# Adding the residual with accumulating transfers instead of on VectorE

### Which function is being tuned?

```python
x = L0_attn_x
xn = _layernorm(x, axis=-1)
x = x + attn(xn) + ffn(xn)
# attn: z = sigmoid(xn Wz + bz); h = scan(1 - z, z * (xn Wh + bh)); sigmoid(h Wg + bg) * h
# ffn:  square(relu(xn Ws1)) Ws2, plus experts whose weight is 1 after truncation (hardly ever taken)
```

### What does the change do?

In all tiles but the last, VectorE no longer adds `x_q`. GpSimd issues four transfers a tile that read the slice of x from memory and add it into `y` as they land; in its loop they stand behind the inverse deviation of the tile two further on. The store waits for these transfers, and SyncE no longer loads `x_q` except for the last tile.

```diff
             def store(t):
-                sp.wait_ge(y_ready, K * t + K)
+                sp.wait_ge(x_added, 16 * NQ * (t + 1))
                 for q in range(NQ):
                     sp.dma_start(out_quad[q, :, bass.ts(t, G), :],
                                  y[q * Q:(q + 1) * Q, :, :]).then_inc(y_stored, 16)
...
-            load_quad(0)
             move_xn(1)
             load_tok(2)
             with sp.Fori(1, NT - 2) as t:
                 store(t - 1)
-                load_quad(t)
                 move_xn(t + 1)
                 load_tok(t + 2)
             store(NT - 3)
-            load_quad(NT - 2)
             move_xn(NT - 1)
             store(NT - 2)
             load_quad(NT - 1)
...
             inverse_std(1)
+            def add_x(t):
+
+                pool.wait_ge(y_turned, K * t + K)
+                for q in range(NQ):
+                    pool.dma_start(y[q * Q:(q + 1) * Q, :, :], x_quad[q, :, bass.ts(t, G), :],
+                                   accum_op=ALU.add).then_inc(x_added, 16)
+
             with pool.Fori(2, NT) as t:
                 inverse_std(t)
+                add_x(t - 2)
+            add_x(NT - 2)
...
-                def plus_x(m):
-                    if m == 0:
-                        dve.wait_ge(xq_loaded, 16 * NQ * (t + 1))
-                    dve.wait_ge(y_turned, K * t + m + 1)
-                    dve.tensor_tensor(y[:, :, feats(m)], y[:, :, feats(m)], x_q[:, :, feats(m)], ALU.add).then_inc(y_ready, 1)
...
                 turn_y(0)
                 plus_ffn(1)
                 turn_y(1)
-                plus_x(0)
-                plus_x(1)
                 gated(3)
                 next_x((), (3,))
                 plus_ffn(2)
                 turn_y(2)
                 plus_ffn(3)
-                plus_x(2)
                 turn_y(3)
-                plus_x(3)
```

More of the change, by code:

```diff
@@ L155, in minlstm_gated_moe_kernel @@
             sem(n) for n in ("sum_ready", "y_turned", "y_ready", "y_stored"))
+        x_added = sem("x_added")
         out_turned, plus_x_ready = sem("out_turned"), sem("plus_x_ready")
@@ L288, in _ @@
             for half in range(2):
-                sp.wait_ge(y_ready, K * (NT - 1) + K + half)
+                sp.wait_ge(y_ready, K + half)
                 g = half_groups(half)
@@ L432, in one_tile @@
                     for half in range(2):
-                        act.wait_ge(y_ready, K * t + K + half)
+                        act.wait_ge(y_ready, K + half)
                         g = half_groups(half)
@@ L641, in turn_gated @@
                     if m == 0:
-                        dve.wait_ge(xq_loaded, 16 * NQ * (t + 1))
+                        dve.wait_ge(xq_loaded, 16 * NQ)
                     dve.wait_ge(y_turned, K * t + m + 1)
@@ L658, in turn_out_half @@
                     if half == 0:
-                        dve.wait_ge(y_ready, K * t + 2)
+                        dve.wait_ge(y_ready, 2)
                     dve.transpose(yT[:, m % 2, half_groups(half), :],
@@ L895, in _ @@
             with pe.If(routed > 0):
-                pe.wait_ge(y_ready, K * NT + 1)
+                pe.wait_ge(y_ready, K + 1)
                 pe.sem_inc(fb_y_done, 1)
```

### What did one profiled run look like?

How to read it: one execution, slowest core, us unless ns; L and a number is a source line. 1 busy time by engine, 2 the same in 40 slices (tenths; PEclk the granted TensorE clock), 3 DMA queues, 4 the chain that set the end, 5 groups by cost and what they waited for, 6 DMA issues and landing times.

```text
span 725.7 us, 9909 instructions
## 1 busy us (share of the span) xinstructions
PE 715.2 (99%) x3176; PEld 588.4 (81%) x3176; DVE 532.1 (73%) x895; ACT 241.0 (33%) x403; POOL 24.2 (3%) x38
## 2 busy tenths in 40 slices
PE   9999999999999999999999999999999999999995
PEld 8788888888888888888888888888888888888884
DVE  5898676776768668677786767767686786777666
ACT  3543323323233332423333233233333324234230
POOL 4000000000000000000000000000000000000000
PEclk9999999999999999999999999999999999999998
DMA  8825315253341634406253251533416254160502
GB/s 259 181 84 117 116 30 132 72 123 108 64 109 58 137 94 100 117 24 145 77 116 116 39 131 61 126 105 74 103 54 142 89 110 118 21 141 14 117 1 59
DMA packets 115136, 70.49 MB, mean 97 GB/s; under 512 B 7345, under 2 KB 106161, under 8 KB 115121
## 3 DMA queue, kind: packets, MB, share of 16 engines
q1 hardware_dynamic: 112432, 68.20, 38.6%
q10 hardware_dynamic: 2528, 2.10, 0.9%
q0 software_dynamic: 160, 0.01, 0.0%
HBM read 37.77 MB, written 16.78 MB: 75 GB/s over the span
## 4 chain that ended last, share of the span: by engine, by line
PE 95%; DVE 1%; issue 0%; DVEq 0%
PE pj L786 95%; DVE stats L452 0%; DVE h L581 0%; DVE yT L660 0%; PE tp L786 0%; DVE yT L649 0%; DVE wz_lo L513 0%; DVE y L664 0%; DVE mean_rstd L462 0%; PE tp L842 0%; DVE var_eps L464 0%; DVEq L174 0%; DVE y L652 0%; DVEq L663 0%
## 5 line engine op out<-in xcount | busy, mean ns | idle before, releaser
L568 DVE SCALAR_TENSOR_TENSOR zh<-pj,bias,z 128x512 f32<-128x512 f32 x64 | 48.0, 750 | 108.7 <-PE pj L786 96.6
L392 ACT ACTIVATE z<-pj,bias 128x512 f32<-128x512 f32 x64 | 44.0, 688 | 239.4 <-PE pj L786 237.0
L786 PE MATMUL pj<-xT_lo,wz_hi 128*128 128x512 f32 (+1 forms) x260 | 101.5, 390 | 0.0
L786 PE MATMUL pj<-xT_lo,wh_hi 128*128 128x512 f32 (+1 forms) x260 | 101.5, 390 | 0.0
L786 PE MATMUL pj<-xT_hi,wz_lo 128*128 128x512 f32 (+1 forms) x260 | 101.0, 388 | 0.0
L786 PE MATMUL pj<-xT_hi,wh_lo 128*128 128x512 f32 (+1 forms) x260 | 101.0, 388 | 0.0
L786 PE MATMUL pj<-h_lo,wg_hi 128*128 128x512 f32 x256 | 100.8, 394 | 0.0
L786 PE MATMUL pj<-xT_hi,wz_hi 128*128 128x512 f32 (+1 forms) x260 | 100.2, 386 | 0.3 <-DVE wz_lo L513 0.3
L786 PE MATMUL pj<-h_hi,wg_lo 128*128 128x512 f32 x256 | 100.3, 392 | 0.0
L786 PE MATMUL pj<-xT_hi,wh_hi 128*128 128x512 f32 (+1 forms) x260 | 100.1, 385 | 0.0
L786 PE MATMUL pj<-h_hi,wg_hi 128*128 128x512 f32 x256 | 99.5, 389 | 0.0
(11 more groups left out here) (94 smaller groups left out, 1120.0 us busy)
## 6 DMA issues: line engine op xcount, KB each, us to landing
x_q<-in_L_attn_x_dram SPq DMA_DIRECT2D x64, 256.0 KB, 4.9
x_tok<-in_L_attn_x_dram SPq DMA_DIRECT2D x15, 1024.0 KB, 5.3
xn_q<-x_tok SPq DMA_DIRECT2D x240, 64.0 KB, 2.1
out_dram<-y SPq DMA_DIRECT2D x60, 256.0 KB, 4.1
gate<-in_L_attn_W_g_dram SPq DMA_DIRECT2D x4, 256.0 KB, 8.2
x_tok<-in_L_attn_x_dram SPq DMA_DIRECT2D x2, 256.0 KB, 3.9
x_tok<-in_L_attn_x_dram ACTq DMA_DIRECT2D x2, 256.0 KB, 4.2
hid<-in_L_ffn_Ws_dram SPq DMA_DIRECT2D x4, 128.0 KB, 5.8
```

The lines of the kernel that those rows point to most:

```text
L392: act.activation(z[:, c % 2, :], u[:, :], ACT.Sigmoid, bias=bias[:, c:c + 1]).then_inc(z_a_ready, 1)
L568: dve.scalar_tensor_tensor(zh[:, c % 2, :], pj_bank(Z_H + 2 * c + 1)[:, :], bias[:, K + c:K + c + 1], z[:, c % 2, :], ALU.add, ALU.mult).t ...
L786: mm = pe.matmul(dst, st, mv, start=(i == 0 and j == 0), stop=end)
```

### How long did it take before?

| What | Before |
|---|---|
| Median of 3 runs | 727.69 us (727.66 to 727.71) |
| Profiled execution, its time and its span | 727.45 us, 725.7 us |
| TensorE (PE) busy | 715.2 us, 99% |
| VectorE (DVE) busy | 532.1 us, 73% |
| ScalarE (ACT) busy | 241.0 us, 33% |
| GpSimd (POOL) busy | 24.2 us, 3% |
| Mean granted TensorE clock | 0.997 |
| One addition of x_q to y on VectorE (128x512), median | 0.676 us |
| One turn of xn_q into xT on VectorE (128x512) | 0.70 us |
| An issue of a transfer of 1 or 2 KB by GpSimd | 0.52 us |

### What did the forecast say?

The prediction took the matrix engine, busy 99% of the span, to bound the kernel. Waits of 6.7 us in 14 tiles made 94 us: 727.7 + 94 = 822 us, given as 820 us, range 768 to 885 us.

### What happened to the run time?

Slower: a run takes 19.4% more time than it did.

The changed kernel takes 868.66 us (median of 4 runs, 867.71 to 870.10), against 727.69 us before: 1.194 times as long, 95% interval 1.192 to 1.196. The profiled execution took 870.1 us, with a span of 867.6 us; the span before was 725.7 us, so 141.9 us are to be explained.

What follows compares the result with a forecast made beforehand.

Steps and rivals of the forecast that it cites:

- The main cause: SyncE's queue: a tile's store stands behind a slower path, and the next normalized tile's moves stand behind that store.
- That removing VectorE's additions buys nothing: VectorE, busy 73%: dropping four additions of 0.68 us a tile buys nothing by itself.
- That the matrix engine would wait for hidT_lo in 14 tiles: TensorE, in each of the 14 tiles with both a store and moves: waits 6.7 us a tile.
- The time from the inverse deviation to the landing of the last addition: X, from the inverse deviation's end to the fourth addition's landing: taken as 10.5 us.
- bounds of 9 to 12 us: Estimated range for the last addition's landing after the inverse deviation, with four issues in a row at 1 to 1.5 us each.
- The slack: Before the change, spare time between moves landed plus VectorE's turn and hidT_lo, and TensorE's need of hidT_lo: about 3.3 us.
- The forecast wait: TensorE's wait per tile: X - 3.8 us, X running from inverse deviation to last landing; 6.7 us at X = 10.5.
- The clock: TensorE's granted clock falling after such waits would add to the time; no size given.
- The way in which it could have stayed at 727.5 us: Additions land within 3.8 us, SyncE still starts moves near 384, slack swallows all; same 3%.
- the first term: TensorE's waits for hidT_lo: 6.7 us a tile in 14 tiles, 94 us in all.

### Why was the prediction right, and what it left out?

**The main cause.** SyncE's queue works in order, and the change put the 16 moves of the next normalized tile behind a store that waits for four additions from GpSimd. TensorE needs what is made from those moves. With the moves alone put ahead of the store, and all additions kept, the kernel took 727.69 us, the same as before; with the change as made it took 868.66 us. That is shown, not argued.

**That removing VectorE's additions buys nothing.** Right. VectorE's busy time fell by 31 us, and the kernel with the moves put first, which has that relief too, is neither faster nor slower (ratio 1.000, 0.999 to 1.0009). TensorE was busy for 99% of the span before and never waited for those additions.

**That the matrix engine would wait for hidT_lo in 14 tiles.** (hidT_lo is the low part of the hidden units, which VectorE makes behind the turn of the moved tile.) Right: 14 waits, 107.3 us.

**The time from the inverse deviation to the landing of the last addition.** I took 10.5 us from bounds of 9 to 12 us; it was 9.7 us to the start of the store. The four issues took 4.69 us, 1.17 us each, within the estimate of 1 to 1.5 us, and the store started 5.1 us after the last of them ended, where the forecast had 4.9 to 5.5 us. (The median of 5.9 us to landing is counted from the start of an issue.)

**The slack, and the wait per tile.** The forecast wait was this time less 3.8 us, which gives 5.9 us for 9.7 us; the usual tiles waited 6.7 to 7.3 us. The missing 1 us lies in the moves: they took 11.46 us to issue where they had taken 10.36 us, and the first turn started 418.65 - 405.61 = 13.0 us after their start, against 12.0 us before. They now start right behind a store whose transfers are still under way, and took 11.4 us in the kernels with the additions issued ahead of the inverse deviation and with plain copies too; that this is the reason wasn't isolated. With the moves put first, beside additions in flight, they took 12.3 us to issue in a usual tile. Three tiles waited longer because GpSimd paused between its issues, some 10 us in all. So the first term was 107 us and not 94 us: 14 x 5.9 = 83, and about 14 for the longer moves, and 10 for the pauses.

**The clock: the step that failed.** The prediction named a granted clock that falls in such waits as something that "would add to it", and put nothing for it into its sum. It was 34.8 us, a quarter of the loss: the same 3176 matmuls took 750.0 us instead of 715.2 us, and the mean granted clock of the first 6 us after a wait was 0.50 (1.2 GHz) to 0.76, where the kernel before has 0.997 over its span. With the wait filled by 26 unused matmuls a tile, 26 us of these came back and the time fell from 868.7 to 843.9 us, though nothing else was mended. The Trainium skill, page "TensorE: Matmul & The Clock Gate", section "What's actually happening", says that the default state is the throttled one and that activity releases it. The trace agrees: in a usual tile the clock was at 0.50 after a wait of 7 us without matmuls, and matmuls without any use in that wait kept it at 1.00.

The way in which it could have stayed at 727.5 us, additions that land within 3.8 us of the inverse deviation, didn't come: even as plain copies the four transfers needed 6.95 us. With the additions issued ahead of the inverse deviation, though, as soon as y is turned and 9 us earlier, the store was issued in the usual tiles about when the moves became ready, and the kernel took 734.8 us.

The sum was thus 822 us, given as 820 us, against 868.7 us. The direction and the mechanism of the waits were right, but of the 47 us between sum and result 35 were the clock and some 13 the size of the waits. The bounds of 9 to 12 us alone give some 800 to 842 us. That the measured time lies within the stated range of 768 to 885 us is owed to a margin above them that no term of the sum priced.

### What carries over to other kernels?

Before a wait inside a queue is moved to a later event, look at what stands behind it in the same queue: here a store that nobody was in a hurry for held up moves that the busiest engine needed within 3.3 us of slack, and swapping two lines was worth 141 us. When a wait is put on an engine that never waited before, price its clock too: here each wait cost 2.5 us beyond its own length. And taking work off an engine that the bottleneck didn't wait for was worth nothing here, so it paid for no new latency.

### What did the runs show of the hardware?

- The cost of the fallen clock didn't follow the length of the wait. With plain copies the usual waits were 4.0 to 4.6 us and TensorE's work 752.9 us, 37.7 us over the kernel before or 2.7 us a tile; with usual waits of 7 us it was 2.5 us a tile. With the filled waits the 0.6 to 1.2 us that were left in the usual tiles, and the 2.4 us in the first, took no clock away: it was granted at 1.00 after them. In between it went both ways: the clock was 0.72 in the 6 us after waits of 3.5 and 3.2 us there, and 1.00 after one of 3.6 us in the kernel with the additions ahead of the inverse deviation.
- An adding transfer is cut finer and costs GpSimd more. For the same 256 KB it was 528 packets ((31840 - 160) / 60, the 160 being those of the biases) where the plain one was 80 ((4960 - 160) / 60), 1.17 us to issue against 0.68 us, and 5.9 us from the start of the issue to landing against 4.5 us (medians). The Trainium skill, page "DMA: Bandwidth & Descriptors", section "Anatomy of one DMA — SWDGE (gpsimd) path", calls descriptor generation on this path "small, variable". Here the measurement decides: issuing took up 4.69 of the 9.7 us between the inverse deviation and the store.
- GpSimd pauses between issues of such transfers after a fixed count of them. In the changed kernel and in the three variants that kept the additions, the pauses of 3.0 to 5.4 us came before the 16th, the 31st, the 32nd and the 46th, wherever in time these fell; with plain copies there was one alone, before the 32nd. So they go by the count of the transfers and not by time; what causes them no run isolated.
